# Half of a state-space layer's convolution moved to TensorE, softplus halves interleaved, and the first history step by halves

## The diff under test

- The convolution of half 1 becomes four products into one PSUM bank. Their weights are half 1 of in_w, scaled by each tap (a new input of 256 KB, taps, is multiplied in by GpSimd), and their moving data are the context columns shifted by the tap. Its projection, the ScalarE taps, the GpSimd sum and the VectorE taps of half 1 go, and so do two dummy products.
- Softplus: both Abs on ScalarE, both halves by the same form on VectorE, in the order positive(0), positive(1), less(0), add_log(0), less(1), add_log(1). The relu and the GpSimd sum of half 1 go.
- The normalised z is made on VectorE and no longer on GpSimd.
- The tails are made between the two decays of half 1. The exponents of step 1 lie in two banks, and exp and the product with duT are done by halves.
- Order of TensorE: exponents(2) ahead of B's second rows; C's rows ahead of the states in steps 2, 4 and 6; four dummy products fewer (step 5).
- WHOLE is 2 and no longer 3, so chunk 2's down product goes by fp16 parts. The order of the GpSimd splits changes. The identity is loaded on ScalarE's queue.

```diff
-FILL_START, FILL_CONV, FILL_DT, FILL_STEP, FILL_NORM = 8, 2, 1, 4, 2
-
-WHOLE = 3
+FILL_START, FILL_DT, FILL_STEP, FILL_NORM = 8, 1, 4, 2
+
+WHOLE = 2
...
-            sp.dma_start(ident[:, :], eye).then_inc(ident_in, 16)
+            sp.dma_start(taps_w[:, :, :], taps).then_inc(taps_in, 16)
...
+            pool.wait_ge(first_in, 16)
+            pool.wait_ge(taps_in, 16)
+            nc.gpsimd.tensor_tensor(taps_w[:, :, :], taps_w[:, :, :],
+                                    c1("in_w", P, P).unsqueeze(1).to_broadcast([P, TAPS, P]),
+                                    ALU.mult).then_inc(taps_scaled, 1)
             pool.wait_ge(ident_in, 16)
             pool.wait_ge(A_ready, 1)
             diagonals(1)
-            diagonal(2, 0)
-            pool.wait_ge(two_taps, 2)
-            nc.gpsimd.tensor_tensor(ch[:, 1, :], ch[:, 1, :], tap1[:, :], ALU.add).then_inc(taps_added, 1)
-            diagonal(2, 1)
-            diagonals(3)
-            diagonals(4)
+            diagonals(2)
+            diagonal(3, 0)
             pool.wait_ge(pow_set, 1)
             pool.wait_ge(z_var, 1)
             nc.gpsimd.tensor_tensor(rs1[:, :], mv1[:, :, 1], minus_half[:, :], ALU.pow).then_inc(z_rstd, 1)
+            diagonal(3, 1)
+            diagonal(4, 0)
             one_plus(0)
             one_plus(1)
-            pool.wait_ge(ln_done, H)
-            pool.wait_ge(relu_done, 1)
-            nc.gpsimd.tensor_tensor(sum1[:, :], lnw[:, 1, 0:L], relu1[:, :], ALU.add).then_inc(sum_done, 1)
+            diagonal(4, 1)
             times_u(0)
             times_u(1)
...
-            def leave(s):
-
-                pool.wait_ge(ET_ready, s)
+            def leave_first():
+
                 for h in range(H):
+                    pool.wait_ge(ET1_ready, h + 1)
                     nc.gpsimd.tensor_tensor(
-                        ET[:, s - 1, h, :, :], ET[:, s - 1, h, :, :],
+                        ET[:, 0, h, :, :], ET[:, 0, h, :, :],
                         duT[:, h * P:(h + 1) * P].unsqueeze(1).to_broadcast([P, PAIR, P]),
                         ALU.mult).then_inc(ED_ready, 1)
 
             def leave_both(s):
 
-                pool.wait_ge(ET_ready, s)
+                pool.wait_ge(ET_ready, s - 1)
                 nc.gpsimd.tensor_tensor(
                     ET[:, s - 1, :, :, :], ET[:, s - 1, :, :, :],
                     duT[:, :].rearrange("p (h d) -> p h d", h=H).unsqueeze(2).to_broadcast([P, H, PAIR, P]),
                     ALU.mult).then_inc(ED_ready, H)
-
-            def normal_z(h):
-                pool.wait_ge(z_rstd, 1)
-                pool.wait_ge(z_mean, H)
-                pool.wait_ge(xz_in, 16)
-                nc.gpsimd.tensor_scalar(zn[:, h, :], xzs[:, h, 0:T], mv1[:, h, 0:1], rs1[:, h:h + 1], ALU.subtract,
-                                        ALU.mult).then_inc(zn_ready, 1)
 
             def split_low(c, w):
 
@@ -405,24 +402,23 @@
             pool.wait_ge(later_in, 16)
             nc.gpsimd.tensor_tensor(diagD[:, :, :], ident[:, :].unsqueeze(1).to_broadcast([P, H, P]),
                                     c2("D").unsqueeze(2).to_broadcast([P, H, P]), ALU.mult).then_inc(diagD_ready, 1)
+            diagonal(5, 0)
             pool.wait_ge(duT_kept, 1)
-            leave(1)
-            diagonals(5)
+            leave_first()
+            diagonal(5, 1)
             leave_both(2)
             diagonals(6)
             leave_both(3)
             diagonals(7)
             leave_both(4)
-            normal_z(0)
-            normal_z(1)
+            split_low(0, 0)
             leave_both(5)
-            split_low(0, 0)
+            split_low(0, 1)
             leave_both(6)
             leave_both(7)
             pool.wait_ge(z_sigmoid, 1)
             pool.wait_ge(zn_ready, H)
             nc.gpsimd.tensor_tensor(sz[:, :, :], zn[:, :, :], ez[:, :, :], ALU.mult).then_inc(sz_ready, 1)
-            split_low(0, 1)
             split_low(1, 0)
             split_low(1, 1)
             split_low(2, 0)
@@ -430,33 +426,32 @@
             for c in range(3, 6):
                 split_low(c, 0)
                 split_low(c, 1)
-            split_low_down(WHOLE)
-            for c in (6, 7):
-                split_low(c, 0)
-                split_low(c, 1)
-                split_low_down(WHOLE + c - 5)
-            for c in range(WHOLE + 3, CHUNKS):
+            split_low_down(2)
+            split_low(6, 0)
+            split_low(6, 1)
+            split_low_down(3)
+            split_low_down(4)
+            split_low(7, 0)
+            split_low(7, 1)
+            for c in range(5, CHUNKS):
...
+            act.dma_start(ident[:, :], eye).then_inc(ident_in, 16)
...
-            act.wait_ge(proj_ready, 2)
-            nc.scalar.activation(ch[:, 1, :], proj(1)[:, 0:L], ACT.Identity, scale=tap(1, 0),
-                                 bias=tap(1, TAPS)).then_inc(two_taps, 1)
-            nc.scalar.activation(tap1[:, :], proj(1)[:, 1:1 + L], ACT.Identity, scale=tap(1, 1)).then_inc(two_taps, 1)
             act.wait_ge(Wc_ready, 1)
             nc.scalar.activation(WcT[:, :, :].rearrange("p k d -> p (k d)"), pWc, ACT.Copy).then_inc(Wc_kept, 1)
             act.wait_ge(taps0_done, TAPS)
-            nc.scalar.activation(u[:, 0, :], ch[:, 0, :], ACT.Silu).then_inc(u_ready, 1)
+            nc.scalar.activation(u[:, 0, :], ch[:, :], ACT.Silu).then_inc(u_ready, 1)
             nc.scalar.activation(tg[:, :], c0("g"), ACT.Tanh).then_inc(tg_ready, 1)
-            act.wait_ge(taps1_done, TAPS - 2)
-            nc.scalar.activation(u[:, 1, :], ch[:, 1, :], ACT.Silu).then_inc(u_ready, 1)
+            act.wait_ge(conv1_ready, 1)
+            nc.scalar.activation(u[:, 1, :], conv1, ACT.Silu, bias=tap(1, TAPS)).then_inc(u_ready, 1)
 
             nc.scalar.preload_act_table_set("natural_log_exp_and_others")
 
@@ -468,12 +463,12 @@
                 act.wait_ge(ev_zero, 1)
                 nc.scalar.activation(lnw[:, h, :], ev[:, h, :], ACT.Ln, bias=1.0).then_inc(ln_done, 1)
 
-            act.wait_ge(v_ready, 1)
-            nc.scalar.activation(ev[:, 0, 0:L], pv(0), ACT.Abs).then_inc(abs0_done, 1)
-            act.wait_ge(abs0_done, 1)
-            negative_exp(0)
-            act.wait_ge(abs1_done, 1)
-            negative_exp(1)
+            for h in range(H):
+                act.wait_ge(v_ready, h + 1)
+                nc.scalar.activation(ev[:, h, 0:L], pv(h), ACT.Abs).then_inc(abs_done, 1)
+            for h in range(H):
+                act.wait_ge(abs_done, h + 1)
+                negative_exp(h)
             log_one_plus(0)
             log_one_plus(1)
...
-            full_decay(0)
+            full_decay(0, 0)
+            full_decay(0, 1)
             cut(0)
             act.wait_ge(Bh_ready, 1)
             nc.scalar.activation(Bh[:, :], pBh, ACT.Copy, scale=c0("flag")).then_inc(Bh_kept, 1)
             act.wait_ge(dtT_psum, 1)
             nc.scalar.activation(dtT[:, :], pdtT, ACT.Copy).then_inc(dtT_kept, 1)
-            full_decay(1)
-            cut(1)
+            full_decay(1, 0)
             act.wait_ge(tail_psum, 1)
             for h in range(H):
                 nc.scalar.activation(tail[:, h, :], ptail[:, h * T:(h + 1) * T], ACT.Identity,
                                      bias=dt[:, h, T:T + 1]).then_inc(tail_ready, 1)
+            full_decay(1, 1)
+            cut(1)
             act.wait_ge(duT_psum, 1)
             nc.scalar.activation(duT[:, :], pduT, ACT.Copy).then_inc(duT_kept, 1)
...
-            hist_decay(1)
+            for h in range(H):
+                act.wait_ge(args1_ready, h + 1)
+                nc.scalar.activation(ET[:, 0, h, :, :].rearrange("p k d -> p (k d)"),
+                                     first_args(h), ACT.Exp).then_inc(ET1_ready, 1)
...
-            nc.vector.tensor_scalar(ch[:, 0, :], proj(0)[:, 0:L], tap(0, 0), tap(0, TAPS), ALU.mult,
+            nc.vector.tensor_scalar(ch[:, :], proj[:, 0:L], tap(0, 0), tap(0, TAPS), ALU.mult,
                                     ALU.add).then_inc(taps0_done, 1)
             for k in range(1, TAPS):
                 dve.wait_ge(taps0_done, k)
-                nc.vector.scalar_tensor_tensor(ch[:, 0, :], proj(0)[:, k:k + L], tap(0, k), ch[:, 0, :], ALU.mult,
+                nc.vector.scalar_tensor_tensor(ch[:, :], proj[:, k:k + L], tap(0, k), ch[:, :], ALU.mult,
                                                ALU.add).then_inc(taps0_done, 1)
-            dve.wait_ge(taps_added, 1)
-            for k in range(2, TAPS):
-                if k > 2:
-                    dve.wait_ge(taps1_done, k - 2)
-                nc.vector.scalar_tensor_tensor(ch[:, 1, :], proj(1)[:, k:k + L], tap(1, k), ch[:, 1, :], ALU.mult,
-                                               ALU.add).then_inc(taps1_done, 1)
-
             dve.wait_ge(xz_in, 16)
             for h in range(H):
                 nc.vector.bn_stats(st1[:, h, :], xzs[:, h, :]).then_inc(z_stats, 1)
@@ -652,30 +644,37 @@
```

(127 more changed lines are left out.)

## The computation

```python
# L0_xattn: a selective state-space layer on ctx (4, 256, 128), gated by silu of layernorm(x)
x = jnp.einsum('bld,ed->bel', hidden_states, in_proj_w)            # e: 256 channels
xc = conv_general_dilated(x, conv_w, padding=[(3, 0)], feature_group_count=256)   # 4 taps per channel
x = silu(xc + conv_b[None, :, None])
dt_low, Bm, Cm = jnp.split(jnp.einsum('bdl,ed->bel', x, x_proj_w), [8, 24], axis=1)
dt = softplus(jnp.einsum('brl,dr->bdl', dt_low, dt_proj_w) + dt_proj_b[None, :, None])
A = -jnp.exp(A_log)                                                # (256, 16)
state = state * exp(dt * A) + (dt * u) * B                         # for each of 256 positions, 16 states
y = sum(state * C) + D * u
y = y * silu(z)                                                    # z = layernorm(x)
x = x + tanh(g_xattn) * y
# then a mixture of 32 experts of 96 units, top 8 by softmax
x = x + tanh(g_ffn) * sum_e w_e * (silu(n @ Wg_e) * (n @ Wu_e)) @ Wd_e,   n = layernorm(x)
```

## The kernel as it stood

| what | value |
|---|---|
| median of 3 runs | 75.37 us (75.25 to 75.61) |
| the profiled execution's own time | 75.59 us |
| its span, slowest core | 73.8 us (cores 73.0 to 73.8) |
| granted clock of the slowest core (core 1) | 1.0 |
| PE busy | 67.6 us, 92% |
| GpSimd (POOL) busy | 59.8 us, 81% |
| ScalarE (ACT) busy | 50.1 us, 68% |
| VectorE (DVE) busy | 45.5 us, 62% |
| chain that ended last, by engine | PE 69%, DVE 10%, ACT 7%, POOL 7%, issue 4% |

### Profiler output for the unedited kernel

How to read it: one execution, slowest core, us unless ns; L and a number is a source line. 1 busy time by engine, 2 the same in 40 slices (tenths; PEclk the granted TensorE clock), 3 DMA queues, 4 the chain that set the end, 5 groups by cost and what they waited for, 6 DMA issues and landing times.

```text
span 73.8 us, 1338 instructions; the slowest of 8 cores (73.0 to 73.8 us)
## 1 busy us (share of the span) xinstructions
PE 67.6 (92%) x433; PEld 49.4 (67%) x433; DVE 45.5 (62%) x105; ACT 50.1 (68%) x103; POOL 59.8 (81%) x68
## 2 busy tenths in 40 slices
PE   5999989689997999999998969999999999999950
PEld 2358659456686999889973146667677767777830
DVE  4008778999949889999796556485050516336630
ACT  3357599786568989999999368959353964618300
POOL 2027997885799999996999999999999999998000
PEclk9999999999999999999999999999999999999999
DMA  0978999999889999989700000000000000000002
GB/s 3 207 67 229 283 333 303 360 303 346 216 295 382 366 354 323 343 301 364 282 13 0 0 0 0 0 0 0 0 9 0 0 0 0 0 0 0 0 0 71
DMA packets 2582, 10.62 MB, mean 144 GB/s; under 512 B 520, under 2 KB 1032, under 8 KB 2320
## 3 DMA queue, kind: packets, MB, share of 16 engines
q1 hardware_dynamic: 2432, 10.52, 46.0%
q10 hardware_dynamic: 144, 0.02, 0.2%
HBM read 10.41 MB, written 0.13 MB: 143 GB/s over the span
## 4 chain that ended last, share of the span: by engine, by line
PE 69%; DVE 10%; ACT 7%; POOL 7%; issue 4%; DVEq 0%; POOLq 0%; ACTq 0%
PE ps L937 7%; PE ps L1038 7%; PE ps L1039 7%; PE ps L1044 7%; PE ps L1073 7%; PE ps L922 7%; PE ps L828 5%; PE ps L1064 5%; PE ps L947 4%; PE ps L1055 4%; PE ps L842 3%; POOL ET L371 2%; ACT L461 2%; PE ps L893 2%; POOL ET L379 2%
## 5 line engine op out<-in xcount | busy, mean ns | idle before, releaser
L395 POOL TENSOR_TENSOR early<-wgu,early 128x768 f16<-128x768 f32 x8 | 12.9, 1651 | 0.0
L803 DVE SCALAR_TENSOR_TENSOR softplus<-ps,we,softplus 128x96 f32<-128x96 f32 x32 | 7.9, 309 | 7.1 <-PE ps L1044 5.9
L328 POOL TENSOR_TENSOR diagA<-ident,Aneg 128x256 f32<-128x256 f32 x14 | 8.2, 608 | 4.1 <-DVE Aneg L630 4.1
L608 ACT ACTIVATE hT<-ps 128x384 f16<-128x384 f32 (+1 forms) x8 | 3.9, 491 | 9.1 <-PE ps L1055 9.1
L828 PE MATMUL ps<-zeros 128*128 128x512 bf16 x26 | 9.0, 459 | 1.0 <-POOL zeros L308 0.9
L717 DVE TENSOR_TENSOR_SCAN X<-dA,ps 128x512 f32<-128x512 f32 x7 | 8.5, 1215 | 1.2 <-ACT dA L523 1.0
L523 ACT ACTIVATE dA<-dt,Aneg 128x127 f32<-128x127 f32 x28 | 8.8, 389 | 0.0
L937 PEld LDWEIGHTS ps<-Bh,ET 128*128 128x128 f32 x56 | 6.9, 191 | 1.9 <-issue 1.2
L379 POOL TENSOR_TENSOR ET<-ET,duT 128x512 f32<-128x512 f32 x6 | 7.6, 1272 | 0.3 <-ACT ET L517 0.3
L937 PE MATMUL ps<-Bh,ET 128*128 128x1 f32 x56 | 7.1, 246 | 0.6 <-POOL ET L379 0.4
L922 PE MATMUL ps<-diagA,tail 128*128 128x256 f32 x28 | 7.6, 393 | 0.0
(11 more groups left out here) (163 smaller groups left out, 165.0 us busy)
## 6 DMA issues: line engine op xcount, KB each, us to landing
wgu<-w_gu SPq DMA_DIRECT2D x8, 768.0 KB, 18.7
wd<-w_dn SPq DMA_DIRECT2D x2, 1536.0 KB, 20.3
pk<-first SPq DMA_DIRECT2D x1, 257.5 KB, 3.6
xzs<-xz SPq DMA_DIRECT2D x1, 256.0 KB, 5.7
pk<-later SPq DMA_DIRECT2D x1, 193.0 KB, 6.0
xrs<-xr SPq DMA_DIRECT2D x1, 128.0 KB, 16.5
out<-softplus SPq DMA_DIRECT2D x1, 128.0 KB, 1.7
ident<-eye SPq DMA_DIRECT2D x1, 64.0 KB, 3.5
```

What stands on the lines that cost most here:

```text
L328: nc.gpsimd.tensor_tensor(diagA[:, h, i:i + PAIR, :], ident[:, :].unsqueeze(1).to_broadcast([P, PAIR, P]), Aneg[:, h * NS + PAIR * s:h * N ...
L395: nc.gpsimd.tensor_tensor(lo.rearrange("p k c -> p (k c)"), wgu[:, c, w, :, :].rearrange("p k c -> p (k c)"), hi.rearrange("p k c -> p (k ...
L803: ins = nc.vector.scalar_tensor_tensor(hh[:, c % 2, units], U(c)[:, units], we[:, n:n + 1], sg[:, c % 2, units], ALU.mult, ALU.mult)
```

## Forecast, written ahead of the run

Three stages bound the end: the head as a serial relay between engines, state steps at VectorE's pace, experts at TensorE's. Sum: 0 - 0.4 - 0.3 + 0.1 = -0.6 us, so 74.8 us, range 74.1 to 75.6.

## Timing with the edit

Slower: a run takes 1.4% more time than it did.

The kernel became slower: 76.56 us median (75.65 to 76.80) against 75.48 us (75.25 to 75.61), a ratio of 1.0139 with a 95% interval of 1.0111 to 1.0167. The forecast was 74.8 us. The ratio rests on two of the changed kernel's four executions, 76.56 and 76.55 us; the other two, 76.80 and 75.65 us, are left out of it because the cores of one die were slower there at a lower clock.

A forecast was written before the change was run, and what follows sets the result against it.

The forecast's parts named there:

- Head: Start to tails, a serial relay between engines: silu maybe 0.5 us earlier, v about 0.3 later, net 0 at tails.
- The way named as the strongest to the other side: Head: taps land late and the whole head slips by over 1 us, for 76.0 us; chance of slower 0.15.
- State steps: At VectorE's pace: decays about 0.3 us earlier, a 0.23 us wait for C's rows removed; -0.4 us in all.
- The dropped dummies are not on the path: State step 5, TensorE: dropping the four dummy products was claimed off the path, with no term in the sum.
- Experts: At TensorE's pace: chunk 2's down product goes from 1.29 to 0.98 us, -0.31 us.
- ScalarE's last split: Experts: the last high split on ScalarE comes a chunk later and may cost 0.1 us.

The follow-up runs named there:

- both kinds of dummies: Changed kernel plus three dummy products behind the projection and the four dropped dummies of state step 5 put back: 76.33 us, 1.0085 of before.

## Looking back

### Why the prediction was wrong

**The main cause.** The convolution's new 256 KB of tap weights, loaded and then scaled by GpSimd ahead of TensorE's products, made the kernel slower. With the new convolution but without that load and scaling the kernel took 75.25 us, 0.6% under before; with them 76.56 us, 1.4% over. The new convolution as a whole costs 2.1 us: 77.05 us with it and 74.92 us with the old one put back, both with the four dummy products of state step 5 that the change had dropped. The loss has two forms, both uneven between the cores, and the slowest of eight sets the time.

- *Late data.* GpSimd's scaling began between 4.91 and 6.20 us on the eight cores of the changed kernel, and dtw, which the products for Wc (the combined weights that make softplus's input) need and which is loaded behind the taps, came when TensorE had been waiting for 0.5 to 1.3 us on five of them. In the kernel before one of eight waited, for 0.34 us. In the changed kernel the convolution's products stand behind those that need dtw, so such a wait moves softplus's input as well; with the old convolution back a core waited 1.16 us for dtw, and its first Abs still began at 10.43 us. Since putting dtw on another queue changed nothing (76.64 us), the order within the queue is not the reason; that the added bytes share the same DMA engines would explain it, but no run shows it by itself.
- *The clock.* TensorE starts at the lower pace (eight dummies of 512 columns in 3.60 us; later three took 0.81 us) and on seven cores of the changed kernel it rose at some moment between about 3.8 and 6.4 us, another one on each core. The second projection product used to keep it busy over that stretch, though no run puts it back alone. Without it the slowest core, which had not yet risen, waited 0.53 us for dtw and rose only at 9.59 us: four instructions took 2.08 us instead of 1.03 and the convolution's eight 2.78 instead of 1.89. Cores that had risen waited longer and kept their pace. One of them had the same products begin at 5.90 us, 0.03 us before the slowest core's, and its first Abs came at 10.95 us against 12.77, so in this execution the pace is worth the whole 1.8 us. Three dummies in the gap took 0.7 us back (77.05 to 76.33 us), and with them 1 of 128 cores at full clock ended at 74.6 us or later, against 11 of 80 without.

**Step by step.**

1. *Head: the silu of half 1 may end 0.5 us earlier, v (softplus's input) comes about 0.3 us later, and the sum takes net 0 at the tails, with 0.5 either way.* This step failed. The price of the products at full pace was right (1.89 us for eight instructions), GpSimd's scaling took 1.27 us where 1.2 was estimated, and the way from the first Abs to the first of the seven scans did become 0.37 us shorter. But on the slowest core the silu ended 1.4 us later and the first Abs slipped by 1.78 us, and the median core's first Abs slipped by 0.6 us. The forecast took one core's timeline at full pace and put the wait for data and the pace of TensorE at nothing. The way named as the strongest to the other side, late taps and a head slipping by over 1 us for 76.0 us, is close to what happened, by 0.6 us more; but on the slowest core the late load was dtw, while the scaled taps, ready at 7.20 us, were there before TensorE came to them at 7.80.
2. *State steps: -0.4 us, by decays 0.3 us earlier and a wait of 0.23 us for C's rows removed.* The gain was there. The first scan's wait went from 1.04 to 0.37 us, and C's rows no longer make VectorE wait. The two terms add up to 0.5 us, and the forecast took 0.4 without saying why. The stretch from the first Abs to the last product with C is 0.62 us shorter in all, 0.25 of it behind the first scan; since the softplus and the tails lie in it too, their part can't be told from that of the state steps.
3. *The dropped dummies are not on the path.* Wrong in both directions. Dropped alone from the kernel before they gave 0.5% (75.26 us). Dropped together with the rest of the change, they cost: 52 of 240 cores of five such kernels, against 6 of 176 with the dummies, show a mean granted clock under 0.985. Where the traces show why, the clock had fallen to 0.50 for about 3 us, beginning between 34.5 and 36.1 us, and one such core ended 1.1 us later than another of its execution (73.7 against 72.6 us). The dummies did not keep it up by filling gaps: the changed order leaves TensorE a gap of 0.14 us near 33 us with them and without them, and its busy time from 32 to 36 us is 3.85 to 3.87 us with them and mostly 3.84 to 3.86 without. With the old convolution that made the kernel 0.8% slower (0.998 of before against 0.990). In the changed kernel itself, where a slow head set the time, no such loss shows: with them back it took 1.019 times as long as before, without them 1.014, but the two intervals nearly touch and the second rests on two executions.
4. *Experts: -0.31 us, and 0.1 us lost at ScalarE's last split.* Measured -0.24 us for the whole stretch, against a net of -0.2. Right in the sum; the last split was not measured by itself.

Without the new convolution, and with those dummies, the rest of the change took 74.92 us, 1.0% or 0.7 us under before, where steps 2 and 4 had promised 0.6 us.

The Trainium skill, page "TensorE: Matmul & The Clock Gate", section "What's actually happening", says that the number of slow products at the start varies from run to run; the traces show the same between the cores of one execution, with a projection of 0.60 to 1.23 us for the same two instructions on eight cores. Its section "Seeing it yourself" warns that the recorded clock events can be unreliable and are not to be trusted by themselves; no such event was found here. The windows of the slowest core's head print a granted clock of 1.00 from 6 to 9 us, where the products took twice their time, but the trace holds no record there: the first one stands at 9.59 us, where the products double their pace, and near 36 us record and durations agree too.

What is not settled: which part of the change lets the clock fall near 36 us once the dummies are gone (none was run alone), and what about the dummies keeps it up; whether the load or the scaling of the taps does the harm (they were left out together); whether the convolution's products would do better ahead of those that need dtw; and how what remains over the old convolution with both kinds of dummies (1.4 us by the times, 1.1 us by the longest spans) splits between late taps, late dtw and the dummies' own time.

### What to carry to other kernels

When a product is moved ahead by giving it new input data, ask when the last byte arrives on the slowest core, not on the one in the profile, and what TensorE does until then. Near the start, a wait can be dear on a core whose clock hasn't risen yet, and work that looks spare may be what bridges it. Look at the spread of the cores before the chain of one: here the median core's span went from 73.4 to 73.1 us while the longest grew from 73.8 to 74.8 us.

### What the runs showed of the hardware

- The moment at which TensorE's pace doubles at the start varied by over 2 us between cores with the same instructions (by the spacing of the products at about 3.8 us on core 7 of the changed kernel, at 6.42 us on core 3, and at 9.59 us on core 2, which had waited for data before). Waits of 1.17 and 1.27 us after the rise left the pace as it was. After one of 0.53 us before the rise the next 3.7 us ran at half pace, but after one of 0.45 us, on a core of another run, only the next 1 us.
- The granted clock fell from 1.00 to 0.50 on a core whose TensorE had been busy for 3.85 of the 4 us from 32 to 36 us, and did not fall on others of the same execution busy for 3.84 and 3.85. With four more dummy products near 35 us it fell on hardly any core (6 of 176 against 52 of 240 under a mean of 0.985), though the busy time was nearly the same, 3.85 to 3.87 us. In the kernel before, with those dummies or without, TensorE was busy for all 4 us and no core was under 0.985. So the busy time alone does not tell which core falls.
- Dropping four dummy products of 256 columns gave 0.5% in the kernel before and cost 0.8% in the changed kernel with the old convolution.
- A load of 24 KB, issued at 1.68 us, landed 4.21 us later on the slowest core. With it on another queue the products that need it began between 4.91 and 6.55 us on the eight cores, against 5.26 to 6.26 us.
